# A fused normalisation, a shorter inner norm and reciprocal norms by a power on GpSimd in an eight-stage transformer kernel

### What is the reference?

```
x0 = x                                   # saved
x  = (x - mean) / sqrt(var + 1e-5)       # entry
for layer in range(6):                   # 4 tensors of 512 tokens each
    t = shift_tokens(x)
    q, k, v = split(t @ Wqkv)            # 16 heads of 64
    q = rotate(q / max(norm(q), 1e-12) * q_scale)
    k = rotate(k / max(norm(k), 1e-12) * k_scale)
    x = x + local_attention(q, k, v) @ Wo
    xn = layernorm(shift_tokens(x)) * g + b
    a, gate = split(xn @ W1 + b1)
    x = x + (a * gelu(gate)) @ W2 + b2
x = x0 + x                               # exit
```

### What does the change do?

Five things change together.

1. Reciprocal norms: ScalarE's logarithm and exponential of the 128x32 sums of squares, with the table switch before them, become one `pow` with exponent -0.5 on GpSimd.
2. Inner norm: VectorE's three operations and two waits for each half `k` become two, and the second of them (`xn_low`) is a step of its own, later in the order; the product with the gain moves from ScalarE into VectorE's first operation. `("xn", 1)` comes one unit earlier.
3. Entry and exit of the local transformer, sections of their own with barriers before, join its section. The four tensors are normalised in a pipeline over eight PSUM banks, the save runs beside them, and ScalarE does the first half of the first `Wqkv` split; a projection waits only for its own blocks of `Wqkv`. The exit's load starts after the last scores, and three of four tensors are added during the last pass.
4. Ternary stage: separate semaphores for the two weights, the weight sums and means earlier, the first two `up` steps of the next tensor before the end of this one.
5. Cross attentions: separate semaphores for `wk`, `wv`, `wq`, vectors and the rest, other order of loads, two PSUM areas for the values.

```diff
+    V_BANKS = (5, 0)
+        wk_loaded, wv_loaded, wq_loaded, loaded = s.sig("wk_loaded"), s.sig("wv_loaded"), s.sig("wq_loaded"), s.sig("weights_loaded")
+        vec_loaded = s.sig("vectors_loaded")
...
-                    pe.wait_ge(kv_loaded.sem, 64)
+                    pe.wait_ge(wk_loaded.sem, 32)
...
-                        pe.wait_ge(loaded.sem, n_loads[0])
+                        pe.wait_ge(wq_loaded.sem, 16)
...
-            between = {(0, 2): ["mean"], (0, 4): ["var"], (0, 5): [("xn", 0)], (1, 1): [("xn", 1)], (1, 4): [("up", 0)],
+            between = {(0, 2): ["mean"], (0, 4): ["var"], (0, 5): [("xn", 0)], (1, 0): [("xn", 1)], (1, 1): [("xn_low", 0)], (1, 2): [("xn_low", 1)], (1, 4): [("up", 0)],
...
             def project(nxt, t, i):
                 n, u = 6 * t + i, UNITS[i]
+                if t == 0 and nxt % B == 0:
+                    pe.wait_ge(qkv_split.sem, qkv_split.at(nxt // B, 2 * KD * (i + 1)))
...
-                        dve.tensor_tensor(sums, sums, floor[:, :].broadcast_to([P, 32]), ALU.max).then_inc(clamped.sem, 1)
+                        dve.tensor_scalar(sums, sums, 1e-24, None, ALU.max).then_inc(clamped.sem, 1)
...
-                        dve.tensor_tensor(ln.xc[:, k, :], ln.xc[:, k, :], ln.rstd[:, :], ALU.mult).then_inc(scaled.sem, 1)
-                        dve.wait_ge(scaled.sem, scaled.at(it, k + 1))
-                        bias = gb[:, 1, k:k + 1].broadcast_to([P, T])
-                        dve.scalar_tensor_tensor(out=xn_full[:, :], in0=ln.xc[:, k, :], scalar=gb[:, 0, k:k + 1], in1=bias,
-                                                 op0=ALU.mult, op1=ALU.add).then_inc(biased_ready.sem, 1)
-                        dve.wait_ge(biased_ready.sem, biased_ready.at(it, k + 1))
+                        dve.scalar_tensor_tensor(out=ln.xc[:, k, :], in0=ln.xc[:, k, :], scalar=gb[:, 0, k:k + 1], in1=ln.rstd[:, :],
+                                                 op0=ALU.mult, op1=ALU.mult).then_inc(scaled.sem, 1)
+                    elif name == "xn_low":
+                        k = at[0]
                         dve.wait_ge(xn_high.sem, xn_high.at(it, k + 1))
-                        dve.tensor_tensor(xn_low[:, k, :], xn_full[:, :], xn[:, k, :], ALU.subtract).then_inc(xn_split.sem, 1)
+                        dve.scalar_tensor_tensor(out=xn_low[:, k, :], in0=ln.xc[:, k, :], scalar=gb[:, 1, k:k + 1], in1=xn[:, k, :],
+                                                 op0=ALU.add, op1=ALU.subtract).then_inc(xn_split.sem, 1)
...
+            center(0)
+            center(1)
+            center(2)
+            enter(0)
+            center(3)
+            enter(1)
+            dve.wait_ge(entered.sem, 1)
+            stage(0)
+            enter(2)
+            enter(3)
             scale_tables(0)
-            stage(0)
             for n, blk in enumerate(qkv_blocks):
-                split_block(0, n, blk, qkv_in, qkv_split)
+                low_block(n, blk)
+            dve.wait_ge(entered.sem, B)
             rest(None, 0)
...
         @block.gpsimd
...
+                    pool.wait_ge(clamped.sem, clamped.at(nxt, t + 1))
+                    sums, norms = (v[:, t % 2, :, :].rearrange("p u h -> p (u h)") for v in (ss, rn))
+                    pool.tensor_tensor(norms, sums, exponent[:, :].broadcast_to([P, 32]), ALU.pow).then_inc(rn_ready.sem, 1)
                     pool.wait_ge(rope_ready.sem, rope_ready.at(nxt, 4 * t + 4))
                     pool.wait_ge(rn_ready.sem, rn_ready.at(nxt, t + 1))
...
         @block.scalar
...
-                act.wait_ge(clamped.sem, clamped.at(nxt, t + 1))
-                act.activation(rn[:, t % 2, :, :], ss[:, t % 2, :, :], ACT.Ln, scale=2.0 ** SHIFT).then_inc(logn.sem, 1)
-                act.wait_ge(logn.sem, logn.at(nxt, t + 1))
-                act.activation(rn[:, t % 2, :, :], rn[:, t % 2, :, :], ACT.Exp, scale=-0.5, bias=eps_norm[:, :])\
-                    .then_inc(rn_ready.sem, 1)
...
-                    elif name == "norm":
-                        if gelu_last:
-                            act.preload_act_table_set("natural_log_exp_and_others")
-                            gelu_last = False
-                        norm(nxt, *at)
...
-            lambda: (enter_inner_stream(nc, K, saved), local_transformer(nc, K, a), leave_inner_stream(nc, K, saved)),
+            lambda: local_transformer(nc, K, a, saved),
```

More of the change, by code:

```diff
@@ L423, in out @@
             def out(b, c):
+                if b == 0 and c == 0:
+                    pe.wait_ge(loaded.sem, n_loads[0])
                 pe.wait_ge(ot_taken.sem, ot_taken.at(b, c + 1))
@@ L431, in up @@
             def up(b, f):
+                if b == 0 and f == 0:
+                    pe.wait_ge(loaded.sem, n_loads[0])
                 if f == 0:
@@ L653, in leave_inner_stream @@
[L653 to L672, removed]
@@ L703, in bitnet @@
         yt = s.sb("y_scaled", [P, KD, T])
-        loaded, vec_loaded = s.sig("weights_loaded", 16), s.sig("vectors_loaded", 16 * 2)
+        loaded, vec_loaded = [s.sig(f"w{n + 1}_loaded") for n in range(2)], s.sig("vectors_loaded", 16 * 2)
         ws_ready, wm_ready, wmean_ready = s.sig("weight_sums_ready"), s.sig("weight_means_ready"), s.sig("weight_means_taken")
@@ L754, in bitnet @@
                 order += extra[c]
-        order += [("largest", B - 1)] + [("down", B - 2, c) for c in range(NH)] + [("maxturn", B - 1, 1), ("spread", B - 1, 1)]
+        order += [("largest", B - 1, 1)] + [("down", B - 2, c) for c in range(NH)] + [("maxturn", B - 1, 1), ("spread", B - 1, 1)]
         order += [("update", B - 2)]
@@ L770, in _ @@
                 sp.dma_start(dst, src).then_inc(vec_loaded.sem, 16)
-            sp.wait_ge(loaded.sem, 32)
+            sp.dma_start(w[:, 1, :].rearrange("p (k n) -> p k n", k=NH), a["L1_ffn_w2"].rearrange("(k p) n -> p k n", p=P))\
+                .then_inc(loaded[1].sem, 16)
+            for n in range(2):
+                sp.wait_ge(loaded[n].sem, 16)
             sp.wait_ge(vec_loaded.sem, 32)
@@ L783, in _, with mean_of_weights @@
         def _(pe):
-            def sums():
-                pe.wait_ge(ws_ready.sem, 1)
-                pe.matmul(ps[:, Y_BANKS[0], 0:2], K.mean[:, :], wsum[:, :], start=True, stop=True).then_inc(wm_ready.sem, 1)
+            def mean_of_weights(n):
+                pe.wait_ge(ws_ready.sem, n + 1)
+                pe.matmul(ps[:, Y_BANKS[0], n:n + 1], K.mean[:, :], wsum[:, n:n + 1], start=True, stop=True).then_inc(wm_ready.sem, 1)
             def maxturn(b, n):
@@ L858, in _ @@
                     ln.pe_var(pe, b)
-                elif what == "sums":
-                    sums()
+                elif what == "wmean":
+                    mean_of_weights(*at)
                 elif what == "maxturn":
@@ L874, in _, with sum_of_weights, mean_of_weights @@
             dve.memset(hp[:, :, :], 0.0).then_inc(pads.sem, 1)
[L876 to L885, removed]
+            def sum_of_weights(n):
+                dve.wait_ge(loaded[n].sem, 16)
+                dve.tensor_reduce(wsum[:, n:n + 1], w[:, n, :], AX.X, ALU.add, apply_absolute_value=True).then_inc(ws_ready.sem, 1)
+            def mean_of_weights(n):
+                dve.wait_ge(wm_ready.sem, n + 1)
+                chained(w_step, dve.tensor_scalar(wmean[:, n:n + 1], ps[:, Y_BANKS[0], n:n + 1], 1.0 / HID, 1e-5, ALU.mult, ALU.max))
+                dve.reciprocal(winv[:, n:n + 1], wmean[:, n:n + 1]).then_inc(wmean_ready.sem, 1)
+                dve.wait_ge(wmean_ready.sem, n + 1)
             counts = {}
@@ L952, in _ @@
                                       apply_absolute_value=True).then_inc(run_ready.sem, 1)
-                elif what == "sums":
-                    sums()
+                elif what == "wsum":
+                    sum_of_weights(*at)
+                elif what == "wmean":
+                    mean_of_weights(*at)
                 elif what == "weights":
@@ L964, in _ @@
                     up(b, *at)
-                elif what == "conv" and at[0] == 5:
-                    largest(b, 0)
                 elif what == "update":
@@ L994, in _ @@
                     c = at[0]
+                    if b == 0 and c == 0:
+                        act.wait_ge(vec_loaded.sem, 32)
                     act.wait_ge(conv_ready.sem, conv_ready.at(b, c + 1))
@@ L1347, in local_transformer @@
         qk_tok = tok[:, :].rearrange("p (u n) -> p u n", u=2)
+        in_centered = [qT[:, 2 * b:2 * b + 2, :] for b in range(B)]
+        in_squares = [vw[:, 1 + b, :].rearrange("p (k t) -> p k t", k=KD) for b in range(B)]
+        in_rstd = [vw[:, 5 + b // 2, b % 2 * T:(b % 2 + 1) * T] for b in range(B)]
+        outer = kT[:, :, :].rearrange("p a n -> p (a n)")[:, 0:KD * B * T].rearrange("p (k b t) -> p k b t", k=KD, b=B)
+        x_saved, outer_loaded = s.sig("x_saved"), s.sig("outer_x_loaded")
+        in_mean, in_centered_ready, in_sq, in_var = s.sig("in_mean_ready"), s.sig("in_centered"), s.sig("in_squares_ready"), s.sig("in_var_ready")
```

(82 more changed lines are left out.)

149 lines of the change are left out of this document (54 added, 95 removed).

### What does the profiler show before the change?

One profiled execution on the slowest core, in us unless ns is written; L12 is line 12 of the kernel. 1 busy time (PEld: TensorE's weight loads), 2 busy tenths in 40 slices (PEclk: granted clock), 3 DMA queues, 4 the chain that ended last, 5 costly groups with the idle time before them and its releaser, 6 DMA issues. The chain is left out here.

```text
span 4393.8 us, 69685 instructions
## 1 busy us (share of the span) xinstructions
PE 3966.3 (90%) x27258; PEld 2110.3 (48%) x27258; DVE 2659.9 (61%) x4515; ACT 2073.1 (47%) x5389; POOL 1238.0 (28%) x1020
## 2 busy tenths in 40 slices
PE   7989878896899999999999999999999999996988
PEld 2544334342455555555555555555555555552543
DVE  2321247532777777768776877678767777774432
ACT  1222213121566555666566666555666656661232
POOL 0000000000533455326522653336523552330000
PEclk8999989897999999999999999999999999997899
DMA  1000000001200111002100110011100210000000
GB/s 62 1 22 1 12 20 1 20 0 34 66 18 18 40 39 37 16 16 59 32 18 13 52 47 18 18 30 50 35 16 16 59 35 13 18 18 32 1 23 19
DMA packets 70823, 114.50 MB, mean 26 GB/s; under 512 B 21676, under 2 KB 41320, under 8 KB 70248
## 3 DMA queue, kind: packets, MB, share of 16 engines
q1 hardware_dynamic: 70504, 110.11, 9.1%
HBM read 61.85 MB, written 4.19 MB: 15 GB/s over the span
## 5 line engine op out<-in xcount | busy, mean ns | idle before, releaser
L1866 POOL TENSOR_TENSOR l2f_by_token<-l2f_by_token,l2f_sin_part 128x512 f32<-128x512 f32 x384 | 508.4, 1326 | 1735.3 <-DVE l2f_sin_part L1731 1735.3
L41 PE MATMUL l2f_ps<-l2f_wqkv,l2f_xs 128*128 128x512 f32 x1152 | 677.9, 588 | 62.8 <-DVE l2f_sin_part L1731 36.4
L1944 ACT ACTIVATE l2f_by_token<-l2f_ps,l2f_neg_max 128x128 f32<-128x128 f32 x1536 | 547.3, 415 | 33.5 <-DVE l2f_neg_max L1739 33.5
L1872 POOL TENSOR_TENSOR l2f_by_token<-l2f_by_token,l2f_rnorm 128x512 f32<-128x512 f32 x384 | 409.9, 1098 | 204.1 <-ACT l2f_rnorm L1922 204.1
L42 PE MATMUL l2f_ps<-l2f_wqkv_low,l2f_xs 128*128 128x512 bf16 x1152 | 451.0, 392 | 0.0
L43 PE MATMUL l2f_ps<-l2f_wqkv,l2f_xs_low 128*128 128x512 bf16 x1152 | 448.9, 390 | 0.0
L1727 DVE TENSOR_TENSOR l2f_by_token<-l2f_ps,l2f_rotary 128x512 f32<-128x512 f32 x384 | 262.5, 684 | 199.6 <-ACT l2f_qk_squares L1911 195.5
L1911 ACT ACTIVATE l2f_qk_squares<-l2f_ps 128x512 f32<-128x512 f32 x384 | 222.0, 591 | 341.5 <-PE l2f_ps L43 341.5
L1944 ACT ACTIVATION_READ_ACCUMULATOR l2f_by_token<-l2f_ps,l2f_neg_max 128x1 f32 x1536 | 379.0, 255 | 0.0
L1586 PE MATMUL l2f_ps<-l2f_qT,l2f_wo 128*128 128x512 f32 x768 | 378.4, 615 | 0.0
L42 PE MATMUL l2f_ps<-l2f_lows,l2f_w 128*128 128x512 bf16 (+2 forms) x864 | 345.6, 400 | 0.0
(11 more groups left out here) (425 smaller groups left out, 7281.2 us busy)
## 6 DMA issues: line engine op xcount, KB each, us to landing
l2f_v_by_window<-l2f_v_by_window SPq DMA_DIRECT2D x168, 256.0 KB, 3.1
l2f_by_token<-in_L_ffn_Wqkv SPq DMA_DIRECT2D x72, 256.0 KB, 2.9
l2f_by_token<-in_L_ffn_W SPq DMA_DIRECT2D x36, 256.0 KB, 2.8
l2f_wo<-in_L_ffn_Wo SPq DMA_DIRECT2D x6, 1024.0 KB, 5.4
l2f_rotary<-in_rotary SPq DMA_DIRECT2D x6, 512.0 KB, 3.7
x<-in_xT SPq DMA_DIRECT2D x2, 1024.0 KB, 6.5
l0f_w<-in_L_ffn_W SPq DMA_DIRECT2D x2, 1024.0 KB
l1f_weights<-in_L_ffn_w SPq DMA_DIRECT2D x2, 1024.0 KB, 6.2
```

Of the source, the lines that this page charges most:

```text
L41: pe.matmul(out, weights[0].bitcast(F32R), moving[0].bitcast(F32R), start=start, stop=False)
L1866: pool.tensor_tensor(part, part, tsn[:, n % 2, :], ALU.add).then_inc(rope_ready.sem, 1)
L1872: pool.tensor_tensor(view, view, r, ALU.mult).then_inc(tok_ready.sem, 1)
L1944: ins = act.activation(prob[:, p % 2, (a2 * NT + t) * P:(a2 * NT + t + 1) * P], ps[:, h % 4, t * P:(t + 1) * P], ACT.Exp, bias=negmax[:, h ...
```

### What were the times without the change?

| | before |
|---|---|
| time, median of three | 4396.53 us |
| profiled execution, its time / span | 4395.61 / 4393.8 us |
| TensorE busy | 3966.3 us (90%) |
| VectorE / ScalarE / GpSimd busy | 2659.9 / 2073.1 / 1238.0 us |
| mean granted TensorE clock | 0.956 |
| local transformer passes, 1120 to 4050 us | TensorE busy 2733.88 of 2930 us, clock 0.98 |
| one pass, 1689 to 1812 us | TensorE 116.83, VectorE 88.56, ScalarE 73.57, GpSimd 39.52 us busy |
| GpSimd add of 128x512 (L1866) / scaling of 128x512 (L1872) | 1326 / 1098 ns, 384 of each |
| ScalarE logarithm (L1920) / exponential (L1922) of 128x32 sums | 229 / 321 ns (medians), 96 of each |
| ScalarE table loads in the passes | 1283 ns each, 93 + 69 + 23 of them |
| cross attentions, TensorE waits for the load of `wv` | 8.0, 3.4, 4.1, 4.2 us |
| cross attentions, TensorE waits for ScalarE's `vblk` | 3.9, 2.1, 2.0, 2.0 us |
| ternary stage, first load issued / first `up` product | 615.54 / 650.02 us |

### Did it help?

Run time went up by 1.5%.

The changed kernel took 4463.16 us, the median of four runs (4448.96 to 4470.15), against 4393.81 us before: a ratio of 1.0152, with a 95% interval of 1.0121 to 1.0184. It is slower by 1.5%, where 4218 us had been forecast. The profiled execution took 4469.26 us, with a span of 4467.5 us.

A forecast was written before the change was run, and what follows sets the result against it. TensorE was taken to bound the kernel, through its waits and half-clock stretches. The terms 85 + 50 + 13 + 12 + 8 + 10 = 178 us off 4393.81 us gave 4218 us, range 4150 to 4300 us.

The forecast's parts named there:

- strongest way to the other side: GpSimd's power for the reciprocal norms: 10 us instead of under 1 us, kernel about 4700 us; chance of slower 0.07.
- The slower case: Token tiles: GpSimd needs about 19 us against some 15, rotations wait about 5 us in each of 96 tiles.
- the term of 85 us: Inner norm: 3.7 of 5.7 us of TensorE's waits and half-clock time come back in each of 23 passes.
- The table switches: ScalarE: the table loads and the logarithm that leave it are off the path elsewhere; no term in the sum.
- Entry, exit, ternary stage and loads: Outside the passes: entry 50 us, exit 13, waits for loads 12, values' area 8, ternary stage's start and seams 10.

### Why was the prediction wrong?

The forecast was 4218 us, 178 us faster; the kernel became 69 us slower.

**The main cause is the reciprocal norms' power on GpSimd.** It takes 5.5 us for 128x32 values on average, 96 times, and a product of the same shape in its place takes 0.24 us and makes the kernel 221 us faster (4241.94 against 4463.16 us). With the norms put back on ScalarE, in 0.23 + 0.32 us and some table switches, the kernel took 4279.75 us; with the power as the only change to the kernel before it took 4588.33 us, 188 us more. The power costs about the same with and without the rest of the change.

**The step that failed: a price taken from another kind of operation.** The prediction had no row for the power, scaled an add of 128x512 (1.3 us) down to 32 columns, "under 1 us", and put the term at nothing in its sum of 178 us. The bound holds for a product of the same shape (0.24 us). The power takes over five times the bound and 23 times the product. It costs by the column: 8 columns took 1.645 us and 32 took 5.425 us, 0.158 us for each column more, where the add takes 1.28 us for 512 of them. The prediction did name a slow power as its strongest way to the other side, but with 10 us and a chance of 0.07. Without a row, nothing in the profile made 0.24 us likelier than 5 us, and the chance was too small. The right price alone would not have mended the forecast: by the prediction's own working GpSimd needs some 9 us for a token tile without the power and has some 15, so a power of 5.5 us would just have fitted and cost about nothing.

The Trainium skill, in "GPSIMD Engine Reference", section 8 (Key points), says that for elementwise work VectorE is structurally about two times faster. The trace agrees as far as it goes: GpSimd's add of 128x512 took 1.28 us, and VectorE's products of 128x512 took 0.68 us. No run here timed a power on VectorE.

**The way in which it costs was also told wrongly.** The slower case was drawn as the rotations of every tile waiting for GpSimd, and TensorE with them, 5 us in each of 96. The rotations do wait: 211.0 us in the changed kernel, against 4.1 us before. But TensorE is hardly held by that. With the power in the first three tiles of a pass alone, where the rotations wait as long (209.9 us), the kernel was 67 us above the one without any power, and each pass 1.7 us; with it in the last tile alone the kernel was 177 us above, and each pass 6.75 us. In the first three tiles TensorE has projections and feed-forward products beside the power, and its new wait for GpSimd (62.4 us in the 23 passes) takes the place of 40.4 us of another wait. Only in the first projections, which have no feed-forward products beside them, did the first three powers cost 5.8 us each, near the 5 us that had been drawn. In the last tile there is little left: the chain of clamp, power, scaling, transposes and scores is in line. In one such pass TensorE waits 2.1 us there, and then its clock stands at 0.50 for some 13 us, while it does the transposes and the first scores, which costs 6.8 us; in 16 of the other 22 passes it is 10.2 us at 0.50, which costs 5.1 us.

Over the 23 passes of the changed kernel, 109.6 of the 158.4 us lost are the same 22154 products taking longer, some 97 us of that by the clock, and 48.8 us are idle time. With a product in the power's place the clock stayed at 1.00 in all of these passes. The Trainium skill, "TensorE: Matmul & The Clock Gate", Part 1, calls the throttled clock the default that activity releases. The trace shows the two levels, 0.50 and 1.00. The fall came behind a wait of 2.1 us, and the lower level then held although TensorE was busy for 11.88 of the next 12 us in that pass.

**The inner norm: the mechanism was half right, the term of 85 us was mis-sized.** It was taken to give back 3.7 of 5.7 us in each of 23 passes: 3.9 us of TensorE's two waits and 1.8 us of the clock behind them. Before the change the clock fell to 0.50 in 12 of the 23 passes and not in every one, for 41.0 us in all, which costs 20.5 us, or 0.9 us in a pass: the waits and the clock held 4.9 us a pass and not 5.7. With all of the change but the power, the passes were 119.69 us long, against 119.66 us before: it gave nothing. The wait for ScalarE's turned queries did go (55.6 us to none), but the one for VectorE's rotary products rose from 35.7 to 76.9 us. The second half of the norm now comes earlier, and ScalarE's squares, without which VectorE cannot rotate, stand in ScalarE's order behind `xn_high`, ScalarE's part of that second half, which waits for VectorE's operation; that took 1.63 us in each pass while GpSimd was ending its scaling and beginning an add, and 0.74 us when GpSimd stood idle. The chain through two engines in fixed orders moved one unit and stayed as long: 3.35 us of waits instead of 3.98, with the clock down to 0.57 behind them. The prediction counted VectorE's work and not this order.

**The table switches** were called off the path. With ScalarE free of norms and switches, and a product on GpSimd, the passes were 1.6 us shorter than with them, and the kernel 38 us. Whether that is the time of the switches or the different moment at which GpSimd then works beside VectorE stays open.

**What was right.** Entry, exit, ternary stage and loads were put at 93 us. The entry gained 44.7 us (50 forecast), the exit 11.0 (13), the ternary stage 21.1 (10), the cross attentions 28.9 (20): together 106 us. With these alone and the inner norm at nothing, one comes to 4288 us, and the kernel without the power took 4279.75 us. That lies within the range of 4150 to 4300 us, but not for the reasons given: the 85 us of the inner norm did not come.

### What carries over to other kernels?

An operation that no row of the profile shows has no price: an add's time per column says nothing of a power's on the same engine. Such a term belongs in the range, or in a run by itself, before it is moved into a chain that repeats 96 times. Ask of each copy of an operation what TensorE still has to do while it runs: the same 5.4 us cost 0.6 us each where projections and feed-forward products stood beside it and 6.75 us at the end of the pass, where a wait of 2 us also took the clock with it. And when work is taken from one engine to shorten a chain, follow the chain in the fixed order of every engine that it goes through: here the chain was waited for because of its place in ScalarE's order, and less work on VectorE did not shorten the pass.

### What did the runs show of the hardware that was not expected?

GpSimd's power over fp32 values took 5.42 us for 128x32, 1.65 us for 128x8, and its product 0.24 us for 128x32.

A wait of 2.1 us was followed by about 13 us at the lower clock in the kernel after, while TensorE was busy with transposes and scores almost all that time. At the same place of the pass the lower level held for 10 to 14 us in 19 of 23 passes. In the kernel before, a wait of 2.4 us ahead of the feed-forward products of 512 columns was followed by the lower level in 12 of 23 passes only, for some 3.4 us each. How long the lower level holds behind a short wait is thus not only a matter of the wait; what else decides it, no run here isolated.

VectorE's operations with two SBUF inputs and GpSimd's cost each other time, and which of the two pays differs. In the kernel after, beside the power and then beside the scaling:

```profile
1773.89 5.86 POOL L1879 TENSOR_TENSOR l2f_rnorm<-l2f_sumsq,l2f_minus_half 128x32 f32<-128x32 f32 x1
...
1777.54 0.74 DVE L1775 SCALAR_TENSOR_TENSOR l2f_centered<-l2f_centered,l2f_ln_gain_bias,l2f_rstd 128x512 f32<-128x512 f32 x1
...
1781.35 2.58 DVE L1780 SCALAR_TENSOR_TENSOR l2f_lows<-l2f_centered,l2f_ln_gain_bias,l2f_xn_high 128x512 bf16<-128x512 f32 x2
```

Beside the power it was GpSimd that paid: VectorE's operation took 0.74 us in all 46 cases, and the 23 powers that it ran beside took 5.86 us each, where the other 73 took 5.42 us. In the kernel with the product, the 23 products beside it took 0.68 us and not 0.24 us. Beside the scaling and the adds it could be VectorE: the same operation took 1.63 us in 23 cases beside the end of the scaling and the start of an add, in the kernel with the norms on ScalarE, and the `xn_low` operations took 1.13 to 1.53 us beside the scaling, against 0.75 us at their fastest. But in the kernel with the product, 23 operations of the first kind took 0.76 us beside the scaling, and one scaling beside each took 1.49 us and not 1.04 us:

```profile
1479.05 0.76 DVE L1775 SCALAR_TENSOR_TENSOR l2f_centered<-l2f_centered,l2f_ln_gain_bias,l2f_rstd 128x512 f32<-128x512 f32 x1
```

The Trainium skill, "GPSIMD Engine Reference", section 8 (Key points), says that GpSimd shares its SBUF interfaces with VectorE and contends with instructions that have two SBUF inputs. The trace agrees: what met such an instruction of VectorE's here, power, product or scaling, took some 0.44 us longer in 23 cases each, or it was VectorE's instruction that took longer.
